# Full cross attention: value products ahead of the row-maximum scores in each double step

## What was changed

In each double step PE issued the x scores of step k, the pair of the even half, the value products of step k-2, and the item of the odd half. Now the value products come right after the x scores, and both ring items follow them. Nothing changes on the other engines, and the order of the items in the ring is the same.

```diff
             for k in range(STEPS + 4):
                 if k < STEPS:
                     x_scores(k)
+                if 2 <= k < STEPS + 2:
+                    values(k - 2)
                 for item in plan.pairs[k]:
                     ring_item(item)
-                if 2 <= k < STEPS + 2:
-                    values(k - 2)
                 for item in plan.after[k]:
                     ring_item(item)
```

## The computation

```python
# layer 0; layer 1 is the same with rotary positions
q_c = _ln(x) @ W_qc + b_qc                       # (B, 256, 128) -> 16 heads of 8
k_c, v_c = jnp.split(_ln(context) @ W_kvc + b_kvc, 2, axis=-1)    # (B, 1601, 128) each
c_attn_w = softmax(einsum('bhqd,bhsd->bhqs', q_c, k_c) * scale)
c_attn_out = einsum('bhqs,bhsd->bhqd', c_attn_w, v_c)
x = x + c_attn_out @ W_cproj + b_cproj
```

## The kernel as it stood

| | |
|---|---|
| time, median of three | 773.09 us |
| the profiled execution's own time | 767.12 us |
| its span, slowest core | 765.3 us |
| PE busy | 577.3 us (75%) |
| DVE busy | 499.9 us (65%) |
| ACT busy | 445.0 us (58%) |
| PE on value products (L1597) | 67.6 us x1664 |
| PE on x scores (L1582) | 48.1 us x832 |
| PE on row-maximum scores (L1505) | 65.6 us x256 |
| DVE on row maxima (L1768) | 129.9 us x256 |
| ACT on exponentials (L1676) | 103.3 us x112 |

### Its profile

The page is one execution under the profiler, slowest core; times in us unless marked ns, Lnnn a source line. Parts: engine busy times, 40 slices in busy tenths (PEclk is TensorE's granted clock), DMA queues, the critical chain, the costliest instruction groups (busy, mean ns, idle before and its releaser), DMA issues. The chain is left out here.

```text
span 765.3 us, 15821 instructions; the slowest of 8 cores (758.2 to 765.3 us)
## 1 busy us (share of the span) xinstructions
PE 577.3 (75%) x6457; PEld 354.8 (46%) x6457; DVE 499.9 (65%) x887; ACT 445.0 (58%) x827; POOL 101.8 (13%) x271
## 2 busy tenths in 40 slices
PE   0488838999978878999988964566866586668986
PEld 0345513456564543465563531234543354445765
DVE  2357218768335547678334438999979999699144
ACT  0247514777762833677862835668856875866434
POOL 3203200264002200340000200000000000000010
PEclk9999967999999996999999986577868787679999
DMA  7133581021104080021000082000000000000000
GB/s 212 80 133 54 94 200 42 2 67 34 35 15 187 2 161 13 16 85 35 3 1 1 9 170 105 1 1 1 1 1 1 1 2 0 1 1 2 2 1 7
DMA packets 17930, 34.04 MB, mean 44 GB/s; under 512 B 2300, under 2 KB 13890, under 8 KB 16962
## 3 DMA queue, kind: packets, MB, share of 16 engines
q1 hardware_dynamic: 17858, 33.04, 16.2%
HBM read 24.70 MB, written 8.33 MB: 43 GB/s over the span
## 5 line engine op out<-in xcount | busy, mean ns | idle before, releaser
L1768 DVE TENSOR_REDUCE mpart<-ring 128x1 f32<-128x400 f32 (+1 forms) x256 | 129.9, 566 | 34.2 <-PE ring L1505 33.2
L1676 ACT ACTIVATE prob<-x_ps 128x1024 f32<-128x1024 f32 (+1 forms) x112 | 103.3, 964 | 11.6 <-PE x_ps L1582 10.9
L2427 ACT ACTIVATE prob<-xa_ps 128x512 f32<-128x512 f32 (+1 forms) x104 | 60.8, 606 | 30.3 <-PE xa_ps L2125 29.5
L2121 PE MATMUL xa_ps<-neg_id,un 128*128 128x128 bf16 (+1 forms) x416 | 49.8, 255 | 36.3 <-ACT prob L2427 36.3
L2344 ACT ACTIVATE un<-s_sb 128x1601 fp8e4<-128x1601 f32 x31 | 47.6, 1536 | 44.7 <-DVE s_sb L2681 44.6
L1505 PE MATMUL ring<-k_st,q_st 64*128 64x400 bf16 (+1 forms) x256 | 65.6, 364 | 10.0 <-DVE mpart L1768 4.4
L1597 PE MATMUL av_ps<-prob,va 128*9 128x128 f32 (+1 forms) x1664 | 67.6, 278 | 0.4 <-ACT o_sb L1681 0.3
L2121 PEld LDWEIGHTS xa_ps<-neg_id,un 128*128 128x128 fp8e4 (+1 forms) x416 | 33.9, 116 | 58.8 <-ACT prob L2427 41.8
L2672 DVE MAX8 mpart<-s_sb 128x8 f32<-128x1601 f32 x32 | 56.8, 1817 | 5.3 <-ACT s_sb L2354 5.3
L2354 ACT ACTIVATE s_sb<-ring 128x400 f32<-128x400 f32 (+1 forms) x128 | 58.7, 524 | 1.5 <-PE ring L1993 0.5
L2675 DVE MATCH_REPLACE8 s_sb<-mpart,s_sb 128x1601 f32<-128x1601 f32 x32 | 57.7, 1812 | 0.0
(11 more groups left out here) (401 smaller groups left out, 1010.7 us busy)
## 6 DMA issues: line engine op xcount, KB each, us to landing
k_st<-kc_dram SPq DMA_DIRECT2D x24, 300.2 KB, 8.8
table<-in_rope SPq DMA_DIRECT2D x2, 1601.0 KB, 10.0
kc_dram<-k SPq DMA_DIRECT2D x9, 300.0 KB, 3.6
ctx_t<-in_ctxT SPq DMA_DIRECT2D x3, 800.5 KB, 5.4
w<-in_w SPq DMA_DIRECT2D x1, 2048.0 KB, 9.5
w<-in_w SPq DMA_DIRECT2D x1, 1856.0 KB, 8.0
kc_dram<-k SPq DMA_DIRECT2D x9, 200.0 KB, 4.3
w<-in_w SPq DMA_DIRECT2D x1, 1664.0 KB, 7.8
```

The lines of the kernel that those rows point to most:

```text
L1676: nc.scalar.activation(prob[0:size, k % NPROB, :, 0:w], x_ps[0:size, 2 * (k % 2):2 * (k % 2) + 2, 0:w], ACT.Exp, scale=HEAD_SCALE).then_in ...
L1768: nc.vector.tensor_reduce(mpart[:, n % 4, 2 * hf + pl, c:c + 1], ring_ps[:, plan.at["s", n, i] % BANKS, 0:chunks[c][1]], AX.X, ALU.max).th ...
L2121: nc.tensor.matmul(x_ps[0:sizes[j], s % XBANKS, k * P:(k + 1) * P], un[:, n % 2, k, keys], p.neg_id[:], start=k == 0, stop=False, skip_gro ...
L2427: nc.scalar.activation(prob[0:size, s % NPROB, :], x_ps[0:size, s % XBANKS, :], ACT.Exp, scale=HEAD_SCALE).then_inc(g["exp"].sem, 1)
```

## Forecast, written ahead of the run

PE, DVE and the pair PE-to-ACT were taken to share the limit; a moved 0.57 us gain not kept, 1.8 us lost in units without projections and some tenths elsewhere made about 2.5 us of loss: 775.5 us, range 769 to 781.

## Timing with the edit

Run time went up by 1.2%.

The changed kernel took 781.65 us (median of four runs, 778.55 to 785.23) against 773.38 us for the kernel before on the same chip (four runs); the ratio is 1.0118, 95% interval 1.0074 to 1.0162. It is slower by about 9 us (9.1 us by the ratio, which leaves out executions in a slower state that kernels here show now and then, and 8.3 us between the medians), and the prediction of 775.5 us (769 to 781) missed it.

A forecast was written before the change was run, and what follows sets the result against it.

The forecast's parts named there:

- DVE's unbroken run of ten: First four double steps of a unit: DVE reduces ten row-maximum scores in 5.04 us; three ring banks limit PE's lead.
- x scores, run, values becomes x scores, values, run, the same sum: First four double steps: values delay the run and tenth score 0.55 us but no longer follow it; 0.57 us gain not kept.
- the 0.55 us taken: First double step: 0.62 us of values ahead of the first score start DVE's run about 0.55 us later.
- the whole 0.57 us: Fourth double step: its two scores start 0.57 us apart before the change; values would run during that wait.
- the way to the other side: DVE's run doesn't bind; PE keeps 0.57 us in seven units of two stages, 8 us, 765 us; faster by over 1%: 0.07.
- the chain from the last reduction over GpSimd, the turn and ACT to the next unit's x scores: Units without projections in odd halves: starts 0.55 us later, 0.1 us slack; 0.45 us in two units per stage, 1.8 us.
- The forecast of a small loss: Whole kernel: about 2.5 us slower, 775.5 us; chance 0.78 within 1%, 0.15 slower by over 1%.

## Afterwards

### Why the prediction was wrong

The main cause of the measured 1.2% is the first double step of each unit: values issued ahead of its first scores let DVE's run of ten row-maximum reductions start 0.66 us later, and that run paces the first four steps. (A unit has seven double steps; each of the two stages has eight units, and six of them hold such a run.) With the new order in the first step alone, each of these twelve units took 0.66 us more (7.9 us at full clock), and the kernel was slower by a ratio of 1.0184; with the old order kept in that step alone, the ratio was 1.0014.

- The prediction said that DVE's unbroken run of ten binds the first four steps, with PE held three banks ahead. That was right. Where the first step's values went ahead of the scores and all other steps kept the old order, the run started 1.26 us behind the unit's first x scores instead of 0.60 and the unit grew by the difference, also with the four scores split so that the fourth waited 0.27 us instead of 0.50. With the values behind all four scores the run started on time but broke for 0.48 us; it ended 0.60 us late, and the unit grew by that.
- The step that failed is "x scores, run, values becomes x scores, values, run, the same sum". The later start cost 0.65 to 0.67 us a unit, more than the 0.55 us taken, because values start 0.33 us behind x scores where scores start 0.23 us behind them. And the fourth step gave the whole 0.57 us back only in four of the twelve units, which have neither a projection nor a combination of heads in that step; in the third to fifth units, which have one, it gave 0.28 to 0.35 us. In units with projections the fifth to seventh steps then cost about 0.2 us more (0.11 + 0.21 - 0.11 in the third unit of the first stage). The sum there is 0.5 us a unit and not zero. The kernel with only the first step put back shows that the smaller return is not DVE's late run: its fourth step still took 2.16 us in such a unit, as after the whole change, against 2.50 before. Which of the fourth step's instructions keeps it there was not isolated. For the same reason the way to the other side, 0.57 us kept in seven units of each stage, was priced too high.
- The prediction said that the chain from the last reduction over GpSimd, the turn and ACT to the next unit's x scores is delayed in units without projections. That was right in kind. The turn waited for GpSimd, and the sixth step took 0.53 to 0.71 us more in all but one of them. But the size was off: 0.45 us was predicted in two units of each stage, and the sixth unit took 0.26 and 0.30 us more and the seventh 0.76 and 0.77 us (first and second stage). The seventh loses most: the sixth unit's late turn also holds back the scores behind it in the ring, DVE idles 0.56 us for them, and its next run ends late (the last row maximum came 6.36 us behind the seventh unit's start with the old order in the first step alone, against 5.68 us before). All in all the units' own cost is 5.9 us where 2.5 us was predicted.
- The granted clock was left out of the sum altogether. PE is partly idle at the start of a stage (busy 3.29 of 5.00 us from 116 to 121 us on the slowest core, at a granted clock of 0.50, the lower of its two levels, 1.2 and 2.4 GHz) and again where the second unit's first x scores wait 0.86 us for ACT. After the change the clock was then 0.52 for 10.6 us on the slowest core; 8 of 16 second units (eight cores, two stages) were 2.3 to 3.7 us above their length at full clock, against none before, and the mean core lost 3.4 us more than before. With the old order in the first two units alone put back, such units were gone and the kernel was slower by a ratio of only 1.005. The Trainium skill, "TensorE: Matmul & The Clock Gate", section "Part 1: The HAM clock gate (the "warmup" mystery)", calls the throttled state the default that activity releases; the trace agrees in that 0.50 was granted while PE was partly idle at the stage's start, and 1.00 came back at 146 us, after 10.6 us in which PE was busy 10.27 us. The fall lies at the second unit's start in most of the eight, ahead of the first step's new wait; what goes with the order is how long the clock stays low, 3.4 us with the old first step and 6.8 or 10.2 us with the new one. Why some cores keep 1.00 through the same waits (PE busy 1.59 of 2.70 us on one core, 1.60 on the other), and why the clock comes back later with the new order, stays open.
- The two sizes together, 5.9 + 3.4 = 9.3 us, agree with the 9.1 us of the ratio, but by luck to the tenth: for six other orders the same sum missed the measured difference by up to 3 us. The forecast of a small loss had the direction and a mechanism, and missed most of the amount.

### What to carry to other kernels

Where one engine's unbroken run of short operations paces a stretch, as DVE's does here, its feeder should issue the run's first item as early as it can, and other work belongs into the gaps in which the feeder is held back anyway. Moving work from behind an item to ahead of it is not neutral: write down when the run starts, whether it breaks, and what its last item releases, step by step, before calling the two orders equal. And where the granted clock can fall again early in a stage, the order of the work behind the fall can change what it costs: here 1.0 to 1.2 us with the old order and 2.3 to 3.7 us with the new one.

### What was not expected of the hardware

The granted clock fell again inside a stage in which PE is busy 85.57 of 94 us (from 128 us on, slowest core), behind one wait of PE for ACT of 0.86 us; one such episode cost 2.3 to 3.7 us with the new order, as much as five to seven units lost by the order itself. It stayed at 0.52 for 10.6 us although PE was busy 10.27 us of them. Values, which are f32, start 0.33 us behind the bf16 x scores where bf16 scores start 0.23 us behind them (189.25 from 188.92 and 184.30 from 184.07); the cause of this 0.1 us was not tested.
